# One more table looked up on chip, ids spread as fp16, dense features turned once, three row buffers

**Profile.** One profiled execution on the slowest core, in us unless ns is written; L12 is line 12 of the kernel. 1 busy time (PEld: TensorE's weight loads), 2 busy tenths in 40 slices (PEclk: granted clock), 3 DMA queues, 4 the chain that ended last, 5 costly groups with the idle time before them and its releaser, 6 DMA issues.

```text
span 115.7 us, 3460 instructions
## 1 busy us (share of the span) xinstructions
PE 95.7 (83%) x1481; PEld 78.1 (68%) x1481; DVE 61.4 (53%) x155; ACT 55.0 (48%) x103; POOL 75.3 (65%) x76
## 2 busy tenths in 40 slices
PE   0327999999999999995799998989787189959892
PEld 0114678887787666873688976989576088947790
DVE  6868987997998999950052413542104202315021
ACT  5009959999999999903223220414122121402121
POOL 3777877777877778787777777767767766000000
PEclk9999999999999999999999999999999976999999
DMA  1999997174678428102112112211211211000000
GB/s 27 287 265 242 292 256 229 48 222 148 171 218 200 128 75 228 38 23 67 52 51 72 47 51 62 57 45 54 65 51 51 68 45 45 23 6 6 0 0 1
DMA packets 6451, 11.62 MB, mean 100 GB/s; under 512 B 2976, under 2 KB 3488, under 8 KB 6437
## 3 DMA queue, kind: packets, MB, share of 16 engines
q1 hardware_dynamic: 4261, 6.96, 21.9%
q0 software_dynamic: 2176, 4.46, 13.7%
HBM read 11.41 MB, written 0.00 MB: 99 GB/s over the span
## 4 chain that ended last, share of the span: by engine, by line
POOL 62%; issue 19%; PE 11%; DMA 4%; POOLq 1%; ACT 1%; DVE 0%
POOL rows L240 62%; PE h_bank L339 3%; PE g_bank L312 2%; DMA rows<-in_tbl,ids_sb 2%; PE h_bank L331 2%; PE m_bank L350 2%; DMA ids_sb<-in_ids 2%; PE t_bank L350 2%; POOLq L72 1%; PE x_bank L296 1%; PE m_bank L358 1%; ACT zt L556 0%; PE t_bank L326 0%; ACT h L565 0%; DVE y L481 0%
## 5 line engine op out<-in xcount | busy, mean ns | idle before, releaser
L240 POOL DMA_INDIRECT rows<-in_tbl,ids_sb x68 | 74.4, 1095 | 21.6 <-issue 20.4
L433 DVE TENSOR_SCALAR hot<-ids_wide,row_of 125x512 fp32r<-125x512 f32 x62 | 26.4, 486 | 4.0 <-ACT ids_wide L528 4.0
L274 PE MATMUL g_bank<-hot,table_hi 125*128 125x512 f32 x76 | 22.8, 440 | 1.1 <-ACT table_hi L508 0.8
L279 PE MATMUL g_bank<-hot,table_lo 125*128 125x512 f32 x76 | 19.5, 401 | 0.0
L274 PEld LDWEIGHTS g_bank<-hot,table_hi 125*128 125x128 f32 x76 | 14.3, 201 | 7.0 <-DVE hot L433 2.8
L279 PEld LDWEIGHTS g_bank<-hot,table_lo 125*128 125x128 f32 x76 | 14.9, 197 | 3.4
L312 PE MATMUL g_bank<-xt 128*32 128x26 f32 x1024 | 13.3, 194 | 4.3 <-issue 2.8
L312 PEld LDWEIGHTS g_bank<-xt 128*32 128x32 f32 x1024 | 11.2, 109 | 6.9 <-issue 5.9
L296 PE MATMUL x_bank<-ident,rows 128*128 128x128 f32 x68 | 11.0, 277 | 3.9 <-DMA rows<-in_tbl,ids_sb 3.8
L339 PE MATMUL h_bank<-zt,w_pairs 128*128 128x128 f32 x96 | 13.3, 302 | 1.1 <-ACT zt L556 1.0
L339 PEld LDWEIGHTS h_bank<-zt,w_pairs 128*128 128x128 f32 x96 | 12.7, 215 | 1.8 <-ACT zt L556 1.8
(11 more groups left out here) (44 smaller groups left out, 73.8 us busy)
## 6 DMA issues: line engine op xcount, KB each, us to landing
table<-in_tbl SPq DMA_DIRECT2D x7, 448.0 KB
table<-in_tbl SPq DMA_DIRECT2D x2, 560.0 KB
rows<-in_tbl,ids_sb POOLq DMA_INDIRECT x68, 4.0
w<-in_W_top SPq DMA_DIRECT2D x1, 512.0 KB
table<-in_tbl SPq DMA_DIRECT2D x7, 52.0 KB
dense_sb<-in_r_dense_features SPq DMA_DIRECT2D x1, 256.0 KB, 6.3
w_dense<-in_W_top SPq DMA_DIRECT2D x1, 256.0 KB, 8.9
w_last<-in_W_top SPq DMA_DIRECT2D x1, 256.0 KB, 9.9
```

Source lines behind the costliest of these rows:

```text
L240: pool.indirect_dma_start(rows[:, t % 2, place_of[s], :], None, tables[s - 1], bass.IndirectOffsetOnAxis(ids_sb[:, t, s - 1:s], 0),).then_ ...
L274: pe.matmul(small_bank[q], table_hi[:, q, c * D:c * D + D], hot[:, q, c, :], start=(c == 0), stop=False)
L279: mm = pe.matmul(small_bank[q], table_lo[:, q, c * D:c * D + D], hot[:, q, c, :], start=False, stop=(c == tc_of[i] - 1))
L433: nc.vector.tensor_scalar(hot[:, q, c, :], ids_wide[:, i % WIDE, :], row_of[:, c:c + 1], None, ALU.is_equal).then_inc(hot_ready_v, 1)
```

**Timings so far.**

| what | value |
| --- | --- |
| time, median of 3 | 119.28 us (118.77 to 119.5) |
| the profiled execution's own time / its span | 117.52 us / 115.7 us |
| busy: PE, DVE, ACT, POOL | 83%, 53%, 48%, 65% of the span |
| chain that ended last, by engine | POOL 62%, issue 19%, PE 11%, DMA 4% |
| first and last interaction start | 53.83 us and 100.65 us |
| ScalarE busy in 20 to 40 us | 9.84 and 9.97 us of each 10 |

**Computes.**

```python
e = jnp.stack([tbl_0[ids[:, 0]], ..., tbl_25[ids[:, 25]]], axis=1)      # 512 x 26 x 128
combined = concatenate([dense[:, None, :], e], axis=1)                  # 512 x 27 x 128
inter = einsum('bfd,bgd->bfg', combined, combined)                      # upper triangle: 351 pairs
h = concatenate([dense, inter[:, iu, ju], dense], axis=1)               # 512 x 607
h = maximum(h @ W_top1 + b_top1, 0.0)                                   # 607 -> 512
h = maximum(h @ W_top2 + b_top2, 0.0)                                   # 512 -> 256
y = h @ W_top3                                                          # 256 -> 1
```

**Change tried.** Ten tables are looked up on chip in place of nine (table 6, with 1250 rows, joins), so that 16 tables are gathered, in 64 indirect DMAs and four groups a tile. The dense features are no part of a group any more: they are transposed once for all tiles, kept contiguous in `dense_t`, and copied into `xt`. Gathered rows have three buffers. Results of neighbouring tables share a bank pair of 1024 words and are copied into `xt` together. A table's one-hot columns are shared out differently between VectorE (`by_vector`) and ScalarE, which gets 22 of 86 (before 14 of 76). The spread ids are kept as fp16 for all tables. The ids come in one DMA. `xt` has 28 slots a sample in place of 32, and the clearing of its last five goes away. The first layer's weights are loaded behind the tables.

```diff
-    small = [f for f in range(T) if tables[f].shape[0] == TR * 8]
-    small += [4, 5]
+    small = [0, 3, 4, 5, 6, 15, 16, 19, 20, 25]
-    by_vector = [{8: (7, 6)[i % 2], 10: 8}[tc_of[i]] for i in range(K)]
+    by_vector = [6, 6, 7, 7, 8, 6, 6, 6, 6, 6]
+    twos = [[0], [1, 2], [3, 4], [5, 6], [7, 8], [9]]
-    groups = [[7, 8, 9, 10], [11, 12, 13, 14], [22, 23, 24, 25], [2, 3, 18, 19], [0, 15]]
+    groups = [[8, 9, 10, 11], [12, 13, 14, 15], [22, 23, 24, 25], [2, 3, 18, 19]]
...
-        ids_t = sb("ids_t", [P, B], F16)
-        pick = sb("pick", [P, K, TR], F16)
-        ids_wide = sb("ids_wide", [TR, WIDE, B])
+        ids_t = sb("ids_t", [K, B], F16)
+        pick = sb("pick", [K, K, TR], F16)
+        ids_wide = sb("ids_wide", [TR, K, B], F16)
-        rows = sb("rows", [P, 2, NG, D])
+        rows = sb("rows", [P, RB, NG, D])
-        xt = sb("xt", [D, B, S])
+        dense_t = sb("dense_t", [D, B])
+        xt = sb("xt", [D, B, SLOTS])
...
-        spread_bank = [h_bank[0], h_bank[1], m_bank]
+        spread_bank = [m_bank, t_bank]
-        small_bank = [g_bank[:, 0:512], g_bank[:, 512:1024]]
+        small_bank = [g_bank, h_both]
...
-            sp.dma_start(ids_sb[:, 0, :], by_tile[:, 0, :]).then_inc(ids_loaded, 16)
-            sp.dma_start(ids_sb[:, 1:NT, :], by_tile[:, 1:NT, :]).then_inc(all_ids_loaded, 16)
+            sp.dma_start(ids_sb[:], ids.rearrange("(p t) f -> p t f", p=P)).then_inc(ids_loaded, 16)
...
-                if t >= 2:
-
-                    pool.wait_ge(x_turned, NX * (t - 1))
+                if t >= RB:
+
+                    pool.wait_ge(x_turned, NX * (t - RB + 1))
...
+            def turn_dense():
+                pe.wait_ge(dense_loaded, 16)
+                for t in range(NT):
+                    mm = pe.transpose(x_bank[0][:, t * P:t * P + P], dense_sb[:, t, :], ident[:])
+                mm.then_inc(dense_turned, 1)
...
-                            mm = pe.matmul(gram[S * j:S * j + S, :, half, i], xt[:, s, :], xt[:, s, 0:M],
+                            mm = pe.matmul(gram[S * j:S * j + F, :, half, i], xt[:, s, 0:F], xt[:, s, 0:M],
...
-                    pe.matmul(h1_out(c), w1_dense[:, c * P:c * P + P], xt[:, t * P:t * P + P, 0], start=(c < 2),
+                    pe.matmul(h1_out(c), w1_dense[:, c * P:c * P + P], dense_t[:, t * P:t * P + P], start=(c < 2),
...
+                layer1_dense(t)
+                turn_next(t, 1)
+                turn_pairs(t)
+                turn_next(t, 2)
+                layer1_pairs(t)
+                turn_next(t, 3)
+                layer2(t, 0)
+                layer2(t, 1)
...
-            nc.vector.memset(xt[:, :, F:S], 0.0).then_inc(xt_cleared, 1)
...
                 nc.scalar.copy(table_hi[:, q, 0:n], table[:, i % TB, 0:n]).then_inc(hi_ready, 1)
+                widen(i)
...
-            def place_small(i):
-                act.wait_ge(small_summed, i + 1)
-                nc.scalar.copy(xt[:, :, small[i] + 1], small_bank[i % 2]).then_inc(small_placed, 1)
+            def place_small(j):
+                two = twos[j]
+                act.wait_ge(small_summed, two[-1] + 1)
+                first, n = small[two[0]] + 1, len(two)
+
+                for a, b in ((0, B),) if j < len(twos) - 1 else ((0, P), (P, B)):
+                    nc.scalar.copy(xt[:, a:b, first:first + n],
+                                   small_bank[j % 2][:, 0:n * B].rearrange("d (r s) -> d s r", r=n)[:, a:b, :],
+                                   ).then_inc(small_placed, 1)
```

More of the change, by code:

```diff
@@ L27, in dlrm_tower @@
     S = 32
+    SLOTS = 28
     M = F - 1
+    RB = 3
     TR = 125
     TB = 4
-    WIDE = 3
-    small = [f for f in range(T) if tables[f].shape[0] == TR * 8]
-    small += [4, 5]
+    small = [0, 3, 4, 5, 6, 15, 16, 19, 20, 25]
     K = len(small)
@@ L38, in dlrm_tower @@
     TCM = max(tc_of)
-    by_vector = [{8: (7, 6)[i % 2], 10: 8}[tc_of[i]] for i in range(K)]
+    by_vector = [6, 6, 7, 7, 8, 6, 6, 6, 6, 6]
+    twos = [[0], [1, 2], [3, 4], [5, 6], [7, 8], [9]]
+    two_of = [j for j, two in enumerate(twos) for i in two]
+    assert all(small[two[-1]] - small[two[0]] == len(two) - 1 for two in twos)
     assert all(tables[f].shape[0] == TR * tc for f, tc in zip(small, tc_of))
     gathered_f = [f for f in range(T) if f not in small]
-    groups = [[7, 8, 9, 10], [11, 12, 13, 14], [22, 23, 24, 25], [2, 3, 18, 19], [0, 15]]
-    assert sorted(s for g in groups for s in g) == sorted([0] + [f + 1 for f in gathered_f])
+    groups = [[8, 9, 10, 11], [12, 13, 14, 15], [22, 23, 24, 25], [2, 3, 18, 19]]
+    assert sorted(s for g in groups for s in g) == [f + 1 for f in gathered_f]
     NX = len(groups)
@@ L50, in dlrm_tower @@
         for s in g:
-            if s:
-                place_of[s] = len(place_of)
+            place_of[s] = len(place_of)
     def runs(group):
@@ L109, in dlrm_tower @@
         b2 = sb("b2", [P, C2])
-        y = sb("y", [1, P, NT])
+        y = distance[0:1, 0, :].rearrange("o (p t) -> o p t", t=NT)
+        w1_last = h1[:].rearrange("p c s -> p (c s)")
         g_bank = ps("g_bank", 1024)
         x_bank = [ps("x_bank0"), ps("x_bank1")]
-        h_bank = [ps("h_bank0"), ps("h_bank1")]
+        h_both = ps("h_both", 1024)
+        h_bank = [h_both[:, 0:512], h_both[:, 512:1024]]
         t_bank = ps("t_bank")
         m_bank = ps("m_bank")
-        spread_bank = [h_bank[0], h_bank[1], m_bank]
+        spread_bank = [m_bank, t_bank]
         gram = g_bank[:].rearrange("p (h x) -> p h x", h=2)[:, :, 0:16 * M].rearrange("p h (i f) -> p f h i", f=M)
-        small_bank = [g_bank[:, 0:512], g_bank[:, 512:1024]]
+        small_bank = [g_bank, h_both]
         def h1_out(c):
@@ L138, in dlrm_tower @@
         ids_wide_ready = sem("ids_wide_ready")
+        pick_ready = sem("pick_ready")
         table_loaded = [sem(f"table_loaded{n}") for n in range(TB)]
@@ L147, in dlrm_tower @@
         small_placed = sem("small_placed")
-        gathered = [[sem(f"gathered{p}_{g}") for g in range(NX)] for p in range(2)]
+        gathered = [[sem(f"gathered{p}_{g}") for g in range(NX)] for p in range(RB)]
         dense_loaded = sem("dense_loaded")
+        dense_turned = sem("dense_turned")
+        dense_kept = sem("dense_kept")
+        dense_placed = sem("dense_placed")
         w1_loaded = sem("w1_loaded")
@@ L153, in dlrm_tower @@
         weights_loaded = sem("weights_loaded")
-        xt_cleared = sem("xt_cleared")
         x_turned = sem("x_turned")
@@ L197, in _ @@
             sp.dma_start(dense_sb[:], dense.rearrange("(p t) d -> p t d", p=P)).then_inc(dense_loaded, 16)
[L198 to L202, removed]
+            load_table(2)
+            load_table(3)
             for i in range(TB, K):
@@ L207, in _ @@
                 load_table(i)
+            sp.dma_start(w1_dense[:], W_top1[0:D, :]).then_inc(w1_loaded, 16)
+            first = D + F * (F - 1) // 2
+            sp.dma_start(w1_last, W_top1[first:first + D, :]).then_inc(w1_loaded, 16)
             sp.wait_ge(w1_cleared, 1)
@@ L216, in _ @@
             sp.wait_ge(y_ready, NT)
-            sp.dma_start(out.rearrange("n o -> o n"), y[:].rearrange("o p t -> o (p t)")).then_inc(y_stored, 16)
+            sp.dma_start(out.rearrange("n o -> o n"), distance[0:1, 0, :]).then_inc(y_stored, 16)
             sp.wait_ge(y_stored, 16)
@@ L231, in _ @@
             for t in range(NT):
-                if t == 1:
-                    pool.wait_ge(all_ids_loaded, 16)
-                if t >= 2:
-                    pool.wait_ge(x_turned, NX * (t - 1))
+                if t >= RB:
+                    pool.wait_ge(x_turned, NX * (t - RB + 1))
                 for g in range(NX):
                     for s in groups[g]:
[L239 to L243, removed]
+                        pool.indirect_dma_start(
+                            rows[:, t % RB, place_of[s], :], None, tables[s - 1],
+                            bass.IndirectOffsetOnAxis(ids_sb[:, t, s - 1:s], 0),
+                        ).then_inc(gathered[t % RB][g], 16)
         @block.tensor
         def _(pe):
[L247 to L252, removed]
             def spread_ids():
@@ L260, in spread_ids, with spread @@
                 pe.wait_ge(ids_t_ready, 1)
-                for i in range(WIDE):
+                pe.wait_ge(pick_ready, 1)
+                for i in range(2):
                     spread(i)
+            def spread(i):
+                if i >= 2:
+                    pe.wait_ge(ids_wide_ready, i - 1)
+                pe.matmul(spread_bank[i % 2][0:TR, 0:B], pick[:, i, :], ids_t[:], start=True,
+                          stop=True).then_inc(ids_spread, 1)
+            def turn_dense():
[3 more added lines that the diff above has]
+                mm.then_inc(dense_turned, 1)
             def look_up(i, q):
                 pe.wait_ge(hi_ready, i + 1)
-                if i >= 2:
-                    pe.wait_ge(small_placed, i - 1)
+                j = two_of[i]
+                if j >= 2:
```

(123 more changed lines are left out.)

13 lines of the change are left out of this document (3 added, 10 removed).

**Outcome.** New time over old: 1.0216, so slower.

The kernel after took 119.83 us in the median of 12 runs (118.75 to 123.22) beside 118.17 us (116.48 to 119.91) for 12 runs of the kernel before. The ratio is 1.0216 with a 95% interval of 1.017 to 1.0262: slower by about 2%. The profiled execution took 118.75 us, with a span of 116.9 us for 115.7 us. This one pair of traces differs by 1.0%, less than the medians do, so the traces tell where the time goes and the ratios how much it is.

A forecast was written before the change was run, and what follows sets the result against it. GpSimd's calls and the on-chip stage plus three TensorE tiles were to bound the kernel together: 59.5 + 39.3 = 98.8 us to the last interaction, 2 us earlier, tail unchanged. Predicted 117.2 us, range 114.8 to 120.2 us.

The forecast's parts named there:

- two paths to the last interaction: GpSimd's gather calls, reaching the last interaction near 98 us, and the on-chip stage plus three TensorE tiles, at 98.8 us.
- the slack: Before the change, TensorE's path alone would reach the last tile near 95 us, over 5 us before its interaction started.
- the length of the stage: On-chip lookup before the tiles: grows from 76 to 86 table slices, first interaction at 59.5 us for 53.83 us.
- ten more slices on TensorE: On-chip stage: 86 table slices for 76, about 0.5 us each on TensorE, 5 us.
- an earlier start: On-chip stage starts 1.5 to 2 us earlier, without the clearing of `xt` and with ids copied first.
- ScalarE's larger share of the one-hots: On-chip stage: 22 slices for 14 on ScalarE, 1.1 to 1.3 us each, some 10 us, plus a wider table.
- The other terms: On-chip stage: 5 us for TensorE's slices, ScalarE's added one-hots, and a start 1.5 to 2 us earlier.
- ScalarE's load: On-chip stage: ScalarE, already full, gets 22 one-hot slices for 14, some 10 us; placing pairs may win 1 to 2 us.
- a free tile: A tile on TensorE that waits for no rows takes 13.6 us before the change, about 13.1 us after.
- The tail: After the last interaction: unchanged, since its first dense layer hides VectorE's packing of the pairs.
- The strongest rival: Tiles on TensorE got slower, by the new width of `xt` and by pauses in the interactions; no chance given.
- The forecast's other side: ScalarE holds the stage until 63 us, last interaction at 102.3 us, 121 us total; slower by over 1%: chance 0.18.

**Why the prediction was wrong.**

**What held in it.** The forecast named two paths to the last interaction, GpSimd's calls and the rows they bring, and the on-chip lookup stage followed by three tiles on TensorE. It said that 64 calls for 68 would shorten the first and the tenth table lengthen the second. Both happened. The last call started at 91.11 us, 4.4 us before the one that had counted, better than the 2.8 us that were forecast.

**Main cause.** The slowdown of 2.2% (ratio 1.0216, 1.017 to 1.0262; 1.0119 when measured once more, 1.0024 to 1.0214) comes from the longer on-chip stage. The first interaction started at 61.10 us instead of 53.83 us, 7.3 us later, and TensorE's own path then ended last, so the shorter GpSimd path bought nothing. Two things above all made the stage longer, and taking back either removed the loss. With table 6 gathered again and the rest of the change kept, the first interaction started at 55.64 us and the ratio was 0.9947 (0.9865 to 1.0029). With ten tables and only the order of work on ScalarE put back, it started at 57.52 us and the ratio was 0.9947 (0.983 to 1.0063). The kernel before with the tenth table on chip and nothing else changed was slower by the same amount as the whole change, ratio 1.0215 (1.0151 to 1.028), but that the two agree is chance: its stage grew by 4.6 us only, less than the slack, and longer pauses in its tiles, described below, added 2.7 us.

**The step that failed: the length of the stage.** The prediction put the first interaction at 59.5 us, with both paths meeting near 98.8 us. Of its 5.7 us of growth 5 us were for ten more slices on TensorE, less 1.5 to 2 us for an earlier start, which leaves some 2.5 us for ScalarE's larger share of the one-hots. The order of work on ScalarE was not in the sum at all, and it cost 3.6 us. Before, ScalarE widened a table's ids first and split off its high part afterwards; now the high part, 1.0 to 1.3 us, comes first, and VectorE, which needs only the ids to begin, waits. VectorE's waits for the ids rose from 4.0 to 11.5 us, and TensorE had gaps at the fourth table. With only that order put back, these waits were 7.7 us, the gaps were gone, and the first interaction started at 57.52 us for 61.10 and 61.38 us in two profiles of the new kernel. With the ids of the next table widened still earlier, it started at 57.83 us.

The other terms came out smaller than forecast, by 2 us together. The tenth table alone moved the first interaction by 4.6 us, from 53.83 to 58.43 us. The stage did start earlier, by 2.4 us (first lookup product at 7.77 us for 10.20 us). Handing six of ScalarE's slices back to VectorE moved the first interaction by 1.2 us. Together, 4.6 + 3.6 + 1.2 - 2.4 = 7.0 us of the 7.3 us; each was measured in a kernel of its own, so that they add up is not shown.

**The term that was counted but mattered less.** The prediction named ScalarE's load, 22 slices for 14, as what could hold the stage. All 22 stayed on ScalarE when the order was put back, and the first interaction came at 57.52 us, earlier than the 59.5 us forecast. Handing six of them back in the new order gave 1.2 us and a ratio of 1.0155 (1.0077 to 1.0234). In-order waiting mattered more than the amount of work.

**The slack was about right.** The prediction read a free tile as 13.6 us, so that TensorE could have been at the last interaction over 5 us before it was. In the trace of before, tile 2 took 19.64 us, with 3.8 us of waits for rows and some 1.5 us lost at a lower granted clock (0.83 over 90 to 100 us) behind them. In the kernel after it took 13.41 us, 6.2 us less. The stage's 7.3 us used up all of this. With the tenth table alone, in the kernel before, 4.6 us should have fitted in, and the time still rose by 2%: the pauses described next were 4.5 us in its three tiles, for 1.83 us (0.73, 0.48 and 0.62) before.

**The tiles and the tail.** A tile was forecast at 13.1 us and took 13.5 us on average; the tail was forecast unchanged and took 15.41 us for 15.05 us. Two things ate what the contiguous dense data saved. The first are pauses for which the trace shows no releaser: 0.86, 1.20, 0.51 and 0.83 us in the tiles (3.4 us for 1.83 us before), 1.96 us in the tail (1.55 us before). With the tenth table alone and the old 32 slots a sample they were larger still, so the narrower slots are not needed for them. The second is VectorE's packing of the pairs. The prediction called the tail unchanged because the first layer's dense product hides that packing, but the dense product got shorter and no longer hides it. TensorE waited for the packed pairs 0.53, 0.31 and 0.73 us, the last of them in the tail; the trace of the kernel before lists no such wait. The strongest rival was that the change had made the tiles themselves slower; against it stand tiles 0 and 1, together 26.98 us for 27.18 us.

**The sum, redone.** Forecast 59.5 + 3 x 13.1 + 15.05 = 113.9 us of span, for 115.7 us before. Measured 61.1 + 3 x 13.46 + 15.4 = 116.9 us. The stage gave 1.6 us of the miss, the tiles 1.1 us, the tail 0.4 us. That the stage missed by only 1.6 us is luck in part: the terms that were counted came out 2 us too large and hid some of the 3.6 us that was not counted. The forecast's other side named a stage that makes TensorE the limit, at 63 us and 121 us of time. That path came true at a smaller overrun, with order in place of load as the cause.

**What stays open.** What ends the pauses in TensorE's stream was not found; no run isolated them. Their places are regular, though. From one to the next TensorE runs 127, 253, 380 or, once, 633 matmuls (one or two more or less), each with its own weight load, and all of these are multiples of about 127. So it is in all eight profiles, and the pauses fall inside an interaction or right behind one, where 128 small matmuls take under 2 us. That ties them to places in TensorE's instruction stream and not to data; a delivery of instructions in blocks would fit, but no run shows it. From the first interaction to the end they sum to 3.4 us in the kernel before, where TensorE also waits 3.8 us for rows, and to 4.8 to 6.4 us in the seven other profiles, where it waits for no rows. So part of the slack that the kernel before seemed to have may have gone into pauses; that the one brings the other is not shown. At the fourth table ScalarE also waits 1.53 us for VectorE's copy of the dense features and then copies them into `xt` for 1.2 us; with the old order the gap closed with this copy still there, and the copy was never moved by itself. The other gains of the change, such as the dense product on contiguous data, were not measured one by one.

**What to carry to other kernels.**

When one path is shortened by moving work onto another, add up the second path to the same event with its pauses and waits included, and move only what its measured idle time can take. Leave some of that idle time unspent: where the rows no longer held TensorE, its unexplained pauses grew. Where one in-order engine feeds another, do first the small piece that the other can start on, here ids of 0.6 us ahead of a copy of 1.0 to 1.3 us. Giving ScalarE six pieces of work fewer gained 1.2 us here; doing them in the right order gained 3.6 us.

**What the runs showed of the hardware.**

- Copying two neighbouring tables of 512 columns each into `xt` took 1.15 us on ScalarE, and a single one 1.16 us in the same kernel (1.10 us before). The second word beside the first cost no time here.
- The first layer's dense product took 275 ns (median) for each matmul record on contiguous data and 397 ns with one word out of every 32. The Trainium skill, "SBUF — State Buffer", section "Door 1: The DMA port swizzle", says that accesses that leave a 16-byte line pay a penalty; this trace agrees in direction, 275 against 397 ns. In the tail it won nothing, since TensorE then waited 0.73 us for VectorE's packed pairs.
- GpSimd's calls came every 1.58 us while VectorE built one-hots and every 1.25 us afterwards. The Trainium skill, "SBUF — State Buffer", section "Who interferes with whom", says that VectorE in a two-port mode and GpSimd shut each other out of a shared port pair for whole instructions. The two spacings fit that, but no run here took VectorE's work away from beside the calls.
- A pause did not always bring the lower clock. In the kernel before, TensorE sat idle for 2.89 us until 92.98 us, and its granted clock was 0.50, the lower of its two levels (1.2 of 2.4 GHz), over 94 to 96 us. In the tail of the kernel after it sat idle for 1.96 us, and the clock stayed full; with ScalarE's order put back it sat idle for 1.97 us in the same place, the granted clock was 0.50 over 104 to 110 us, and the last 24 products took 4.80 us for 2.94 us.
- TensorE's pauses without a releaser, 0.4 to 2.3 us each, stood at multiples of about 127 matmuls with their weight loads in all eight profiles: 380, 380 and 252 matmuls between the four of the kernel before, 127, 253, 380 and 253 between the five of the kernel after.
